# Two of the four float32 sweeps of layer 0 with float16 matmul operands

**Profiler page.** The page is one execution under the profiler, slowest core; times in us unless marked ns, Lnnn a source line. Parts: engine busy times, 40 slices in busy tenths (PEclk is TensorE's granted clock), DMA queues, the critical chain, the costliest instruction groups (busy, mean ns, idle before and its releaser), DMA issues. The chain is left out here.

```text
span 490.6 us, 8494 instructions; the slowest of 8 cores (480.5 to 490.6 us)
## 1 busy us (share of the span) xinstructions
PE 417.3 (85%) x2819; PEld 265.6 (54%) x2819; DVE 327.5 (67%) x889; ACT 311.6 (64%) x725; POOL 180.2 (37%) x194
## 2 busy tenths in 40 slices
PE   4978788897998998989468878999999678999994
PEld 3656334353665665656234544456666425777772
DVE  3796576767477766857573545678882438898873
ACT  4598846474455636354623647399992658888882
POOL 3256323030231606070192001718400148787830
PEclk9987898998999998989957888989999988888886
DMA  7680750000000000000068602743000036000000
GB/s 207 203 340 13 236 165 0 2 0 2 0 1 2 0 1 0 1 1 1 0 174 252 224 1 65 171 112 80 10 3 0 23 91 144 4 1 1 2 2 23
DMA packets 15025, 31.39 MB, mean 64 GB/s; under 512 B 4884, under 2 KB 9316, under 8 KB 14180
## 3 DMA queue, kind: packets, MB, share of 16 engines
q1 hardware_dynamic: 14980, 30.82, 21.4%
HBM read 28.84 MB, written 1.97 MB: 63 GB/s over the span
## 5 line engine op out<-in xcount | busy, mean ns | idle before, releaser
L1681 ACT ACTIVATE l_sc<-l_sc,l_nmax 128x512 f32<-128x512 f32 (+3 forms) x128 | 81.1, 637 | 15.2 <-DVE l_nmax L1746 14.8
L1746 DVE CUSTOM_DVE_ANT_0 l_sc<-bank,l_gb 128x512 f32<-128x512 f32 (+3 forms) x128 | 72.2, 584 | 15.7 <-PE bank L1621 15.0
L1628 PE MATMUL bank<-ident,l_sc 128*128 128x128 f32 x416 | 74.9, 300 | 4.3 <-ACT l_sc L1681 3.2
L1628 PEld LDWEIGHTS bank<-ident,l_sc 128*128 128x128 f32 x416 | 55.7, 152 | 23.4 <-ACT l_sc L1681 14.6
L1714 POOL TENSOR_TENSOR l_gb<-l_position_bias,l_gate 128x512 f32<-128x512 f32 x56 | 58.5, 1062 | 15.2 <-DVE l_nmax L1746 15.2
L1621 PE MATMUL bank<-k_stack,q_stack 96*128 96x512 bf16 (+3 forms) x128 | 46.6, 374 | 1.3 <-DMA k_stack<-l_parts_dram_k 1.3
L869 POOL TENSOR_TENSOR l_lda_upto<-l_upto,l_lda 128x512 f32<-128x512 f32 x16 | 16.1, 1040 | 78.5 <-DVE l_lda L1009 78.5
L1608 DVE COPY l_PT<-bank 128x512 f32<-128x512 f32 (+3 forms) x64 | 37.5, 587 | 3.9 <-PE bank L1628 3.5
L689 PE MATMUL bank<-l_xe,l_position_bias 128*128 128x512 f32 x64 | 32.8, 638 | 3.1 <-PEq L43 3.1
L1638 PE MATMUL bank<-l_PT,l_vm 128*32 128x128 f32 x832 | 32.5, 297 | 0.9 <-DVE l_PT L1608 0.9
L697 PE MATMUL bank<-l_position_bias 128*128 128x512 f32 x64 | 33.0, 622 | 0.0
(11 more groups left out here) (392 smaller groups left out, 927.1 us busy)
## 6 DMA issues: line engine op xcount, KB each, us to landing
l_position_bias<-l_bias_rows_dram SPq DMA_DIRECT2D x16, 448.0 KB, 5.2
l_position_bias<-in_w SPq DMA_DIRECT2D x2, 2048.0 KB
l_xe<-moe_pick SPq DMA_DIRECT2D x1, 2048.0 KB, 8.1
l_position_bias<-moe_coef SPq DMA_DIRECT2D x1, 2048.0 KB, 8.9
l_share<-l_share_dram SPq DMA_DIRECT2D x4, 512.0 KB, 6.1
q_stack<-l_parts_dram_q SPq DMA_DIRECT2D x2, 864.0 KB
k_stack<-l_parts_dram_k SPq DMA_DIRECT2D x6, 288.0 KB
l_parts_dram_q<-l_parts SPq DMA_DIRECT2D x6, 128.0 KB, 1.8
```

Source lines behind the costliest of these rows:

```text
L1628: last = pe.transpose(ps[TURN_BANKS[n % NTURN]][:, j * P:(j + 1) * P], sc[:, n % RING_TILES, j * P:(j + 1) * P], mem["ident"][:, :])
L1681: act.activation(sc[:, n % RING_TILES, 0:k], sc[:, n % RING_TILES, 0:k], ACT.Exp, scale=-1.0, bias=nmax[:, n:n + 1], accum_out=rsum[:, i, ...
L1746: dve.tensor_tensor_reduce(sc[:, n % RING_TILES, 0:k], mem["ps"][SCORE_BANKS[n % NBUF]][:, 0:k], b, 1.0, 3e38, ALU.add, ALU.min, nmax[:, n ...
```

**Starting point.**

- median of 3 runs: 490.55 us (489.29 to 491.05)
- profiled execution, its own time: 492.39 us
- span of its slowest core (core 4): 490.6 us, granted clock 0.900
- spans of all cores: 480.5 to 490.6 us
- TensorE, VectorE, ScalarE, GpSimd busy: 417.3, 327.5, 311.6, 180.2 us
- sweep k = 2 (bfloat16, 16 units), 100.5 to 126.4 us: TensorE busy 22.68 us, VectorE 17.12 us, granted clock 0.93
- sweep k = 3 (float32), 126.4 to 154.3 us: TensorE 26.16 us, VectorE 19.20 us, clock 1.00
- sweep k = 4 (float32), 154.3 to 180.5 us: TensorE 23.58 us, VectorE 18.48 us, clock 1.00
- sweep k = 5 (float32), 180.5 to 207.0 us: TensorE 23.89 us, VectorE 18.63 us, clock 0.94

**Computes.**

```python
def step(carry, inp):
    state, y_prev = carry
    xBC = silu(xBC_t + y_prev @ W_rxbc.T)
    dtr = silu(dt_t + y_prev @ W_rdt.T)
    x_t, Bv, Cv = ...                                   # slices of xBC
    dt = softplus(dtr + dt_bias); dA = exp(dt * A)
    state = state * dA + dt * x_h * B_hn
    y = (state * C_hn).sum(-1) + D_param * x_h
    g = y * silu(z_t)
    yn = g * rsqrt(mean(g * g) + EPS) * norm_w
    return (state, yn), yn @ W_out.T
```

**Patch.** START_SWEEPS stays 3, MID_SWEEPS = 2 is new, and SWEEPS goes from 4 to 2: sweeps k = 3 and 4 use float16 views of the same buffers (the first half of their bytes) and the bfloat16 copies of the constant matrices. In them TensorE turns by a matmul with the identity and no transpose, and VectorE clamps y to +-16 ahead of the subtraction. The pre-activations, dt, decay, Gm, E, g and Y stay float32, and so does the number of weight parts.

```diff
--- before.py
+++ after.py
@@ -88,7 +88,8 @@
 HN = CK * NHM
 BT_COLS = (CK - 1) * P
 START_SWEEPS = 3
-SWEEPS = 4
+MID_SWEEPS = 2
+SWEEPS = 2
 W_PARTS = 3
 SETTLED = 2.0 ** -12
 
@@ -97,6 +98,9 @@
 START_BUFFERS = ("lda_rep", "act", "bT", "GM", "lda_upto", "dtx", "dtxe", "S", "t1")
 START_WEIGHTS = ("lda", "upto", "after", "ident", "ones")
 BF16 = mybir.dt.bfloat16
+F16 = mybir.dt.float16
+MID_BUFFERS = tuple(k for k in START_BUFFERS if k != "t1")
+Y_LIMIT = 16.0
 
 
 def layer0(nc, mem, A, x1, xn, f, pb, bias_dram, prepared, later):
@@ -124,7 +128,9 @@
             S=sb("S", [P, CK - 1, DI]), E=sb("E", [P, 2, TOK]), t1=sb("t1", [P, 2, TOK]), g=sb("g", [P, 2, TOK]), rs=sb("rs", [P, TOK]),
             lda_rep=sb("lda_rep", [P, HN - NHM, HF]), small=sb("small", [P, 2 * CK * NHM]), **{k: sb(k, [P, CK * NHM]) for k in ("dtr", "dt_w", "dt_abs", "dt", "lda", "dt_end")})
         m["ident"], m["ones"] = mem["ident"], mem["ones"]
-        start = dict(m, low=True, **{k: sb("start_" + k, list(m[k].shape), BF16) for k in START_WEIGHTS}, **{k: halved(m[k]) for k in START_BUFFERS})
+        start = dict(m, low=True, **{k: sb("start_" + k, list(m[k].shape), BF16) for k in START_WEIGHTS}, **{k: halved(m[k], BF16) for k in START_BUFFERS})
+        mid = dict(m, mid=True, lda=sb("mid_lda", list(m["lda"].shape), F16), t1=start["t1"], **{k: start[k] for k in START_WEIGHTS[1:]},
+                   **{k: halved(m[k], F16) for k in MID_BUFFERS})
         flag, worst = sb("flag", [1, 1], mybir.dt.int32), sb("worst", [P, 1])
         mix = mixture_memory(sb, pb[:, :, :].rearrange("p h c -> p (h c)"), mem, A, xn, gff)
         mix["coef_dram"] = nc.dram_tensor("moe_coef", (NE, TOK), F32, kind="Internal").ap()
@@ -146,7 +152,7 @@
                 setup_stage(nc, mem, A, x0, m, start, mix, f, prepare, bias_dram, prepared, w_in, w_dt, raw, conv_w, conv_b, vec, w_out, w_raw, wdt_raw)
 
             out = dict(worst=worst, flag=flag, w_out=w_out, x0=x0, x1=x1, xn=xn, gate=gff, scaled=mix["sq"])
-            recurrence(nc, mem, [start] * START_SWEEPS + [m] * SWEEPS, out, mix, prepared["experts_loaded"], routed, later)
+            recurrence(nc, mem, [start] * START_SWEEPS + [mid] * MID_SWEEPS + [m] * SWEEPS, out, mix, prepared["experts_loaded"], routed, later)
         settled = nc.values_load(flag[0:1, 0:1], min_val=0, max_val=1)
         with nc.If(settled < 1):
             nc.all_engine_barrier()
@@ -159,11 +165,11 @@
         nc.end_all_ifs()
 
 
-def halved(t):
+def halved(t, dt):
 
     dims = [f"d{n}" for n in range(len(t.shape) - 1)]
     flat = t[tuple(slice(None) for _ in t.shape)].rearrange(f"p {' '.join(dims)} -> p ({' '.join(dims)})")
-    half = flat[:, 0:int(np.prod(t.shape[1:])) // 2].bitcast(mybir.dt.bfloat16)
+    half = flat[:, 0:int(np.prod(t.shape[1:])) // 2].bitcast(dt)
     return half.rearrange(f"p ({' '.join(dims)}) -> p {' '.join(dims)}", **dict(zip(dims[:-1], t.shape[1:-1])))
 
 
@@ -606,7 +612,7 @@
                  s_done=3, skip_done=2, intra_mm=2, inter_mm=2, t_mul=2, t_add=2, g_done=2, sq_done=2, ms_mm=2, ln_done=2, rs_done=2, y_done=2, fed_back=2, y_kept=2)
 EXACT = ("dt_sum", "y_done", "y_kept")
 FED_BACK = ("dt_mm", "pre_mm", "dt_pre", "pre_done")
-MIXED = ("up_mm", "h_done", "down_mm", "weighted", "summed")
+MIXED = ("bounded", "up_mm", "h_done", "down_mm", "weighted", "summed")
 ENDING = ("diff", "worst_done", "worst_mm", "out_mm", "gated", "gate_done", "scaled", "flag_done", *NORM)
 NORM_BANKS = (2, 3, 4, 5)
 OUT_BANKS = (6, 7)
@@ -624,6 +630,13 @@
 
     def is_low(k):
         return "low" in sweeps[k]
+
+    def is_mid(k):
+        return "mid" in sweeps[k]
+
+    def bounded(k, i):
+
+        return 2 * sum(is_mid(q) for q in range(k)) + i
 
     def count(name, k, i):
 
@@ -711,7 +724,7 @@
 
                 def turn(to, a):
 
-                    if is_low(k):
+                    if is_low(k) or is_mid(k):
                         return pe.matmul(to, a, m["ident"][:, :], start=True, stop=True)
                     return pe.transpose(to, a, m["ident"][:, :])
 
@@ -1078,6 +1091,9 @@
                     else:
                         dve.tensor_tensor(g[:, :, cols], g[:, :, cols], scale, ALU.mult).then_inc(s["y_done"], 1)
                         need(dve, "y_done", k, q + 1)
+                        if is_mid(k):
+                            dve.tensor_scalar(g[:, :, cols], g[:, :, cols], Y_LIMIT, -Y_LIMIT, ALU.min, ALU.max).then_inc(s["bounded"], 1)
+                            dve.wait_ge(s["bounded"], bounded(k, q + 1))
                         need(dve, "y_kept", k, 0)
                         if k < LAST:
                             dve.tensor_tensor(m["Yb"][:, :, after], g[:, :, cols], m["Y"][:, :, cols], ALU.subtract).then_inc(s["fed_back"], 1)
```

**Effect.** The edit cost 4283.4% of the run time.

The changed kernel takes 21,910.9 us (median of 10 runs, 21,414.56 to 22,398.27) against 490.8 us before. Six of the ten runs were more than 1.5% above the fastest, at a lower granted clock, and the ratio leaves them out: 43.8 times as long (43.834, 95% interval 43.481 to 44.187). No run of it ended near the forecast.

A forecast was written before the change was run, and what follows sets the result against it. Each changed sweep, 26.2 us, was taken as a serial chain over three engines with VectorE waiting for TensorE; 3.2 - 0.6 - 0.5 = 2.1 us saved a sweep, 4.2 us for two, gave 486.3 us (482.8 to 489.2, eight times in ten).

The forecast's parts named there:

- 3.2 us of waits: Both changed sweeps: VectorE's three waits for TensorE's float32 matmuls (turned x 0.92, first state product 1.53, past product 0.77 us) all go.
- narrow writes: VectorE in each changed sweep: 0.177 us more for each of two S multiplications, 0.067 us for each of four GM products.
- clamp: One more VectorE pass over 128x512 float32 in each half of a changed sweep, 0.35 to 0.7 us, entered as 0.5.
- these 4.2 us reach the end: Behind layer 0 nothing waits for a transfer that started earlier, so both sweeps' saving of 4.2 us shortens the whole kernel.
- the ways to the other side: Strongest: granted clock falls later; one per cent on about 250 us of attention stages gives back 2.5 us; slower by over 0.5%: 0.04.

**Why the prediction was wrong.**

**The main cause.** The kernel solves a recurrence by seven sweeps, compares y of the last two, and if any value differs by more than 2^-12 (0.00024) it runs a loop of 510 further sweeps. Before, the last change stayed under the bound on all eight cores, though with less than a factor of two to spare on two of them (with the bound halved, two cores looped). With float16 operands and bfloat16 squares in sweeps four and five, y enters the last two float32 sweeps too coarse, and these cannot bring the last change under the bound. It came out above 0.00024 on all cores and above 0.00195 on two. The loop's 510 passes take 20,916 us, about 41 us each; between the two profiled executions (spans of 490.6 and 21,417.5 us) that is all but some 10 us. With float32 squares in these two sweeps all eight cores still looped; with the bound raised to 0.00098 as well, one core did. With the bound at 0.0078 and nothing else altered in the changed kernel the loop was gone and the kernel took 489.45 us; with one more float32 sweep and the old bound it was gone too, at 516.35 us.

**The step that failed.** The prediction added up what each middle sweep saves (3.2 us of waits, less 0.6 us for narrow writes and 0.5 us for a clamp), doubled it, and said that these 4.2 us reach the end, since nothing behind the layer waits for anything else: 486.3 us, 482.8 to 489.2. It took the instructions that run as given. The diff changes the values on which a branch depends, and this branch was neither in the sum nor among the ways to the other side, which named only the clock. The page before gave no sign of it: an untaken loop leaves no rows. It stood in the code (`nc.If(settled < 1)` over `nc.Fori(0, TOK - SWEEPS)`), and the inputs gave a hint: the reference's W_rxbc and W_rdt, which carry the feedback, are drawn and then scaled by 8 and 21.946, so a sweep should shrink an error less than with the unscaled weights. How much it shrinks by was not measured sweep by sweep; on two cores one float32 sweep more took the last change from over 0.00195 to under 0.00024.

**What the operands were worth.** With the loop out of the way (bound at 0.0078) the sum can be judged, and most of it fell too: the kernel took 489.45 us against 490.33 us for the kernel before on the same chip, with an interval (0.9954 to 1.0095) that leaves no room for a saving of 4.2 us. Here is that kernel's fourth sweep (k = 3) in the timeline of its slowest core, from one sum of dt_raw to the next; L1099 writes the feedback of each half, L737 are its matmuls, L710 a filler:

```profile
130.02 0.17 DVE L1007 TENSOR_TENSOR l_dt_raw<-l_dt_raw,l_dtr 128x16 f32<-128x16 f32 x1
...
148.78 0.43 DVE L1095 TENSOR_SCALAR l_g<-l_g 128x512 f32<-128x512 f32 x1
149.24 0.69 DVE L1099 TENSOR_TENSOR l_Yb<-l_g,l_Y 128x512 bf16<-128x512 f32 x1
149.99 3.60 PE L737 MATMUL bank<-l_Yb,l_w_r 128*128 128x256 bf16 x16 [0.60 <-DVE l_Yb L1099]
...
151.68 0.69 DVE L1099 TENSOR_TENSOR l_Yb<-l_g,l_Y 128x512 bf16<-128x512 f32 x1
153.38 1.91 PE L710 MATMUL bank<-l_position_bias 128*128 128x512 f32 x2
...
155.75 0.18 DVE L1007 TENSOR_TENSOR l_dt_raw<-l_dt_raw,l_dtr 128x16 f32<-128x16 f32 x1
```

And the same sweep of the kernel before, on its slowest core (L994, L1083, L724 and L697 are the same lines there):

```profile
128.70 0.17 DVE L994 TENSOR_TENSOR l_dt_raw<-l_dt_raw,l_dtr 128x16 f32<-128x16 f32 x1
...
150.64 0.69 DVE L1083 TENSOR_TENSOR l_Yb<-l_g,l_Y 128x512 bf16<-128x512 f32 x1
151.69 1.92 PE L724 MATMUL bank<-l_Yb,l_w_r 128*128 128x256 bf16 x16
153.44 1.02 PE L697 MATMUL bank<-l_position_bias 128*128 128x512 f32 x2
153.57 0.69 DVE L1083 TENSOR_TENSOR l_Yb<-l_g,l_Y 128x512 bf16<-128x512 f32 x1
...
154.94 0.17 DVE L994 TENSOR_TENSOR l_dt_raw<-l_dt_raw,l_dtr 128x16 f32<-128x16 f32 x1
```

Up to the first feedback write the forecast held, and more: it starts 19.22 us after dt_raw, where it started after 21.94 us, 2.7 us earlier (2.1 were forecast; the second write is 3.2 us earlier). Then 2.2 of these 2.7 us are given back: the same sixteen bfloat16 matmuls take 3.60 us in place of 1.92 us, the filler 1.91 us in place of 1.02 us, and the sweep ends after 25.73 us in place of 26.24 us. The granted clock goes with it. The stretches of the kernel with the raised bound, then those of the kernel before (stretch, its length, busy us and count of TensorE, its weight loads, VectorE, ScalarE and GpSimd, granted clock, DMA):

```profile
149.99:155.08 5.09, 5.09 (x18) 2.91 (x19) 2.32 (x4) 0.36 (x1) 0.00 (x0) 0.50 0.00 0
130.02:155.75 25.73, 19.79 (x118) 10.65 (x116) 19.97 (x46) 14.67 (x30) 7.30 (x7) 0.80 0.00 1
```

```profile
128.70:154.94 26.24, 24.50 (x163) 17.06 (x162) 19.16 (x44) 15.08 (x30) 7.31 (x7) 1.00 0.00 1
```

With TensorE busy for 24.50 of 26.24 us the clock stayed at 1.00; with 19.79 of 25.73 us it was 0.80 on average and 0.50, the 1.2 GHz level, in the very stretch where TensorE is back on the path. It is so on all eight cores: this sweep took 26.24 us at 1.00 before, and 25.5 to 25.7 us at 0.73 to 0.80 in the kernel with the raised bound. That agrees with the Trainium skill, "TensorE: Matmul & The Clock Gate", section "What's actually happening": "the default state is throttled, and activity releases the throttle." The clock was not varied by itself; that the lower activity brought it down is argued from these rows.

The fifth sweep (k = 4), the second one changed, gained less and gave back as much. On the same core its first feedback write starts 20.70 us after dt_raw (21.94 us before), 1.2 us earlier and not 2.7; then the same sixteen matmuls take 3.59 us, 2.2 us are lost again, and it ends after 27.21 us, later than the 26.24 us of the slowest core before. The missing 1.5 us are in two VectorE instructions that now meet GpSimd's additions for the experts (L877, L864 before), first with the raised bound, then before:

```profile
165.27 1.27 POOL L877 TENSOR_TENSOR l_gff<-l_gff,ln_sq 128x512 f32<-128x512 f32 x1
...
166.00 1.08 DVE L1066 TENSOR_TENSOR l_GM<-l_decay,l_Gm 128x512 f16<-128x512 f32 x1
166.69 1.53 POOL L877 TENSOR_TENSOR l_gff<-l_gff,ln_rs 128x512 f32<-128x512 f32 x1
167.01 1.49 DVE L1061 TENSOR_TENSOR l_S<-l_S,l_small 128x256 f16<-128x256 f16 x1
```

```profile
165.86 1.27 POOL L864 TENSOR_TENSOR l_gff<-l_gff,ln_rs 128x512 f32<-128x512 f32 x1
...
167.61 0.68 DVE L1053 TENSOR_TENSOR l_GM<-l_decay,l_Gm 128x512 f32<-128x512 f32 x1
168.20 0.42 DVE L1048 TENSOR_TENSOR l_S<-l_S,l_small 128x256 f32<-128x256 f32 x1
```

Before, GpSimd is done (167.13 us) when VectorE multiplies; in the changed sweep VectorE has no wait left ahead of these two and starts them while GpSimd still adds. They take 1.08 and 1.49 us in place of 0.68 and 0.42 us, on all eight cores at this place; in the sweep before, where GpSimd is done in time, none is long. That the overlap is the cause is argued from these rows, as no run moved the additions. Over both changed sweeps the mean of the eight cores went from 53.54 to 52.17 us: 1.4 us saved of the 4.2 forecast. In that mean the second sweep has two lengths in either kernel: before, 26.2 us on three cores and 27.9 us, at a clock of 0.94, on five; with the raised bound, 25.7 to 25.8 us on four and 27.2 to 27.3 us on four.

**Step by step.** That three waits for float32 matmuls end and give 3.2 us a sweep: right, none of them is left, and the second feedback write of the first changed sweep starts 3.2 us earlier. That narrow writes cost 0.6 us a sweep: wrong as a price of the format, since a float16 write takes what a float32 write does (682 and about 420 ns), and the means of 749 and 594 ns came from single instructions of 1.5 us in the first sweep, which also ran beside GpSimd's work. That the two long instructions of the second sweep add 1.5 us, near the 1.2 us forecast for both sweeps, is luck. That the clamp costs 0.35 to 0.7 us: right, 0.43 us in each half. That the clock is the danger: right in kind, but it was put in the later layers, and it halved in the changed sweeps themselves, with 2.2 us given back in each on the slowest core; behind the comparison the profiled executions show no loss (236.4 to 240.4 us with the raised bound, 236.4 to 248.1 us before). That nothing else is executed: wrong, and this alone decided the time.

**What stays open.** Which of the float16 operands (decays, states, x) carries most of the rounding was not tried, nor the bfloat16 squares alone, nor the kernel without the clamp, nor whether a single middle sweep in front of three float32 ones would stay under the bound.

**What to carry to other kernels.**

Where a kernel checks its own result and falls back, the first question on a change of precision is whether the check still passes; what the instructions cost comes after it. Here 1.4 us was to be had in two sweeps, and 20,916 us was at stake, and the margin was measured by moving the bound alone, core by core, in one kernel each. Taking work from TensorE where other engines set the pace can also come with a lower clock, so that the matmuls which do lie on the path run at half speed (3.60 us in place of 1.92). An engine that starts earlier can run into work of another that it used to miss (1.5 us here). And a mean over a dozen instructions of which one was long is no price of a data type: look at the single instructions, and at what ran beside the long one.

**What the runs showed of the hardware.**

The granted clock went to its 1.2 GHz level in the first changed sweep of the kernel with the raised bound, where TensorE's longest rest was 1.23 us. In the next sweep the longest rest was 1.96 us, ahead of 160.97 us, and 161 to 166 us then ran at 0.66:

```profile
160.97 0.33 PE L728 MATMUL bank<-l_start_ident,l_act 128*128 128x128 bf16 x3 [1.96 <-DVE l_small L1034]
```

```profile
161.00:166.00 5.00, 4.89 (x29) 2.46 (x29) 4.10 (x11) 4.59 (x9) 5.00 (x6) 0.66 0.01 3
```

A rest of one length can go either way. In the kernel before, ahead of the same matmuls of the sweep k = 4, TensorE rested 1.64 us on core 0 and 1.63 us on core 4; core 0 then ran at 0.50 (first row) and needed 27.92 us for the sweep, core 4 stayed at 1.00 (second row) and needed 26.24 us:

```profile
162.00:165.00 3.00, 3.00 (x10) 1.96 (x10) 1.15 (x2) 1.42 (x2) 3.00 (x4) 0.50 0.03 5
```

```profile
161.00:164.00 3.00, 3.00 (x18) 2.00 (x18) 1.49 (x4) 1.70 (x3) 3.00 (x4) 1.00 0.00 0
```

The clamp, one pass with constants over 128x512 float32, took 0.43 us, and the two-input pass of that size 0.69 us. The Trainium skill, "VectorE: DVE Perf Modes", section "Mode 2×_2P — use both read ports for one tensor", states that a float32 tensor_scalar runs at twice the rate and a float32 tensor_tensor does not. The trace agrees in the order and not in the size: over whole instructions it is 1.6 times as fast (0.69 against 0.43 us).
